# Cross-attention block: the last value chunk of two batches computed in one

### Which function is being tuned?

```
x = x + xattn(layernorm(x), ctx)        # the change acts here
    hidden = concat([ctx, latents], 1)              # 822 rows in each batch
    q = latents @ Wq.T ; k = hidden @ Wk.T ; v = hidden @ Wv.T    # 16 heads on 4 KV heads of 96
    attn = softmax(q k^T / sqrt(96)) ; out = (attn v) @ Wo.T
x = x + ffn(layernorm(x))               # a dense layer with a selected low rank
x = x + masks(layernorm(x), ctx)        # top 60 of the channels by ctx
x = x + routed_low_rank(layernorm(x))
```

### What does the change do?

The last 54 rows of a batch are all latents, which are known from the start. The chunk of an even batch now holds its own last 54 rows, ten columns of zeros, and the last 54 rows of the next batch at row 64; c16 is 64 columns wider for that. An odd batch makes no such chunk and reads rows 64 to 117 of the pair's. Its fillers are spread anew: 48 key units in slots 0 to 15, 32 value units in slots 16 to 29, the last 16 in slots 30 to 36. To find the room, the ring of context buffers goes from five to four, and that of the probabilities from four to three. Where a semaphore counted the chunk that is left out, its neighbour counts two.

```diff
+PAIR_ROW = 64
+NS_PAIR = (SC - 1) * P + PAIR_ROW + S_LAST
-CR, TR = 5, 3
+CR, TR = 4, 3
...
-        (c16,), _ = row(region_y, ("c16", [P, 2, J, NS], F16))
+        (c16,), _ = row(region_y, ("c16", [P, 2, J, NS_PAIR], F16))
...
-            ("p16", [P, 4, 2, GT], F16), ("o32", [P, GT], F32),
+            ("p16", [P, 3, 2, GT], F16), ("o32", [P, GT], F32),
...
-        def units_at(k):
+        def units_at(b, k):
+            if b % 2:
+                done = [3 * n if n < 16 else K_UNITS + round(32 * (n - 16) / 14) if n <= 30
+                        else 80 + round(16 * (n - 30) / (LAST - 30)) for n in (k, k + 1)]
+                return [u if u < K_UNITS + 3 * J // 2 else u + J // 2 for u in range(*done)]
...
+        def chunk_rows(at, c):
+            first = PAIR_ROW if c == SC - 1 and at % 2 else 0
+            return slice(first, first + chunk(c)[1])
+        def value_chunk(b, n):
+            c = V_ORDER[n]
+            if c == SC - 1:
+                return c, slice(c * P, NS_PAIR), NS_PAIR - c * P
+            return (c,) + chunk(c)
+        def parts_signalled(b, n):
+            return 2 if n == 2 and b % 2 else 1
...
+            def pair_latents(b):
+                for l in range(2):
+                    sp.dma_start(c16[:, l, :, NS_PAIR - S_LAST:NS_PAIR],
+                                 y_dram[l][:, :, (b + 2) * NQ - S_LAST:(b + 2) * NQ]).then_inc(lat_paired, 16)
...
             def value_hi(b, n):
+                c, _, w = value_chunk(b, n)
+                if c == SC - 1 and b % 2:
+                    return
                 acc_part(b, KB + n)
...
-                act.wait_ge(pv_step, s + 1)
-                nc.scalar.activation(p16[0:w, k % 4, 0, :], stp[0:w, 0:GT], ACT.Exp, scale=SCALE).then_inc(exp_done, 1)
+                act.wait_ge(pv_step, s + 2)
+                nc.scalar.activation(p16[own, s % 3, 0, :], stp[own, 0:GT], ACT.Exp, scale=SCALE).then_inc(exp_done, 1)
...
             def value_unit(b, n, j0):
+                c, keys, w = value_chunk(b, n)
                 if j0 == 0:
                     pe.wait_ge(acc_evac, ACC2 + b * PER_B + (2, 2, 3, 3, 4)[n])
-                keys, w = chunk(V_ORDER[n])
+                    if c == SC - 1:
+                        pe.wait_ge(lat_paired, 32 * (b // 2) + 32)
```

More of the change, by code:

```diff
@@ L99, in build @@
         region_y = region_x + J * NT * 4
-        region_c = region_y + 2 * J * NS * 2
+        region_t = region_y + 2 * J * NS * 2
+        region_c = region_y + 2 * J * NS_PAIR * 2
         (x,), _ = row(region_x, ("x", [P, J, NT], F32))
@@ L152, in build @@
         (edge, band, wr32, wr16, ones16, mix_sum, route_sum), at = row(
-            region_c, ("edge", [P, 2 * EDGE + P], F32), ("band", [P, 2, 3, P], F32), ("wr32", [P, J, EH], F32),
+            region_t, ("edge", [P, 2 * EDGE + P], F32), ("band", [P, 2, 3, P], F32), ("wr32", [P, J, EH], F32),
             ("wr16", [P, 2, J, EH + 1], F16), ("ones16", [P, P], F16), ("mix_sum", [P, 1], F32),
             ("route_sum", [P, EH], F32))
-        assert at <= region_c + 2 * NT * 4
+        assert at <= region_t + 2 * NT * 4
         (maps, sf, z, zc, zs, att), at = row(
-            region_c + 2 * NT * 4, ("maps", [P, 2, 2, J + 2, NB], F32), ("sf", [P, 2, NH_TOK], F32),
+            region_t + 2 * NT * 4, ("maps", [P, 2, 2, J + 2, NB], F32), ("sf", [P, 2, NH_TOK], F32),
             ("z", [P, 2, J * NB], F32), ("zc", [P, 2, J * NB], F32), ("zs", [P, 6, 2], F32), ("att", [P, 2, J, NB], F32))
-        assert at <= region_c + 6 * NT * 4
-        (oT,), at = row(region_c, ("oT", [P, 2, QB, NH_TOK], F16))
-        assert at <= region_c + 6 * NT * 4
+        assert at <= region_t + 6 * NT * 4
+        (oT,), at = row(region_t, ("oT", [P, 2, QB, NH_TOK], F16))
+        assert at <= region_t + 6 * NT * 4
         (w32_c, w16_c, acc_s3, acc_q3), region_sq = row(
-            region_c + 6 * NT * 4, ("w32_c", [P, 2, J, P], F32), ("w16_c", [P, 2, 2, J, P], F16),
+            region_t + 6 * NT * 4, ("w32_c", [P, 2, J, P], F32), ("w16_c", [P, 2, 2, J, P], F16),
             ("acc_s3", [P, NT], F32), ("acc_q3", [P, NT], F32))
@@ L223, in build @@
         o_evac, ohi_done, olo_done = sem("o_evac"), sem("ohi_done"), sem("olo_done")
-        set_done = sem("set_done")
+        set_done, lat_paired = sem("set_done"), sem("lat_paired")
         bad_step, bad_summed = sem("bad_step"), sem("bad_summed")
@@ L538, in _ @@
                 load_c(g + CR)
+            pair_latents(0)
             store_q(QB - 1, 1)
@@ L584, in loads @@
                         load_latents(b + 1)
+                        if b % 2:
+                            pair_latents(b + 1)
                     if k in EARLY_C and b < NB - 1:
@@ L720, in chunk_lo @@
                 s = slot(at, k)
-                w = chunk(k % SC)[1]
+                own = slice(0, chunk_rows(at, k % SC).stop)
                 pool.wait_ge(exp_done, 2 * s + 4)
-                nc.gpsimd.tensor_tensor(p16[0:w, k % 4, 1, :], p32[0:w, k % 2, :], p16[0:w, k % 4, 0, :],
+                nc.gpsimd.tensor_tensor(p16[own, s % 3, 1, :], p32[own, k % 2, :], p16[own, s % 3, 0, :],
                                         ALU.subtract).then_inc(plo_done, 1)
@@ L955, in value_hi @@
             def value_hi(b, n):
+                c, _, w = value_chunk(b, n)
+                if c == SC - 1 and b % 2:
+                    return
                 acc_part(b, KB + n)
-                c = V_ORDER[n]
-                w = chunk(c)[1]
                 if not isinstance(b, int) or b > 0:
@@ L961, in value_hi @@
                 nc.scalar.activation(v16[0:w, 0, c, :, 0:HD], heads_of(acc[0:w, V_BANK[n], 0:KD]), ACT.Copy,
-                                     scale=1.0 / WS).then_inc(acc_hi, 1)
+                                     scale=1.0 / WS).then_inc(acc_hi, parts_signalled(b, n))
             def context_hi(b, j):
@@ L976, in chunk_exp @@
                 s = slot(at, k)
-                w = chunk(k % SC)[1]
+                own = chunk_rows(at, k % SC)
                 act.wait_ge(st_done, s + 2)
                 act.wait_ge(plo_done, s + 1)
-                nc.scalar.activation(p32[0:w, k % 2, :], stp[0:w, 0:GT], ACT.Exp, scale=SCALE).then_inc(exp_done, 1)
-                act.wait_ge(pv_step, s + 1)
-                nc.scalar.activation(p16[0:w, k % 4, 0, :], stp[0:w, 0:GT], ACT.Exp, scale=SCALE).then_inc(exp_done, 1)
+                nc.scalar.activation(p32[own, k % 2, :], stp[own, 0:GT], ACT.Exp, scale=SCALE).then_inc(exp_done, 1)
+                act.wait_ge(pv_step, s + 2)
+                nc.scalar.activation(p16[own, s % 3, 0, :], stp[own, 0:GT], ACT.Exp, scale=SCALE).then_inc(exp_done, 1)
             def out_keep(at, kv):
@@ L1327, in value_unit @@
                 if j0 == J - 2:
-                    mm.then_inc(acc_done, 1)
+                    mm.then_inc(acc_done, parts_signalled(b, n))
             def value_final(b, u):
@@ L1385, in keys_scores @@
                 for rows, l, r in ((HD + G, 0, 0), (HD, 1, 0), (HD, 0, 1)):
-                    mm = nc.tensor.matmul(stp[0:w, 0:GT], kT[odd][0:rows, l, kv, keys],
+                    mm = nc.tensor.matmul(stp[chunk_rows(at, c), 0:GT], kT[odd][0:rows, l, kv, keys],
                                           q16[odd][0:rows, r, heads, :].rearrange("p h t -> p (h t)"),
@@ L1393, in weighted_values @@
                 kv, c = k // SC, k % SC
-                w = chunk(c)[1]
+                own = chunk_rows(at, c)
                 if kv == 0:
@@ L1400, in weighted_values @@
                 for l, r in HI_LO:
-                    mm = nc.tensor.matmul(pvo[0:HD + 1, 0:GT], v16[0:w, l, c, kv, :],
-                                          p16[0:w, k % 4, r, :], start=(c == 0 and (l, r) == (0, 0)),
+                    mm = nc.tensor.matmul(pvo[0:HD + 1, 0:GT], v16[own, l, c, kv, :],
+                                          p16[own, s % 3, r, :], start=(c == 0 and (l, r) == (0, 0)),
                                           stop=(c == SC - 1 and l == 1))
@@ L1447, in phase2 @@
                     mine = at is not None and k < SLOTS
-                    units = list(units_at(k)) if b is not None else []
+                    units = list(units_at(b, k)) if b is not None else []
                     outs = list(out_units_at(k)) if b is None else []
@@ L1901, in value_lo @@
             def value_lo(b, n):
+                c, _, w = value_chunk(b, n)
+                if c == SC - 1 and b % 2:
+                    return
                 dve.wait_ge(acc_hi, ACC2 + b * PER_B + KB + n + 1)
-                c = V_ORDER[n]
-                w = chunk(c)[1]
                 split_lo(v16[0:w, 1, c, :, 0:HD], heads_of(acc[0:w, V_BANK[n], 0:KD]), v16[0:w, 0, c, :, 0:HD], 1.0 / WS)\
-                    .then_inc(acc_evac, 1)
+                    .then_inc(acc_evac, parts_signalled(b, n))
             def head_peak(at, h):
@@ L1959, in phase2 @@
                             nc.vector.memset(t, value).then_inc(set_done, 1)
```

(5 more changed lines are left out.)

### What did one profiled run look like?

The page is one execution under the profiler, slowest core; times in us unless marked ns, Lnnn a source line. Parts: engine busy times, 40 slices in busy tenths (PEclk is TensorE's granted clock), DMA queues, the critical chain, the costliest instruction groups (busy, mean ns, idle before and its releaser), DMA issues. The chain is left out here.

```text
span 2211.4 us, 32608 instructions
## 1 busy us (share of the span) xinstructions
PE 2033.6 (92%) x11700; PEld 1165.1 (53%) x11700; DVE 1688.1 (76%) x4501; ACT 729.6 (33%) x1473; POOL 686.4 (31%) x630
## 2 busy tenths in 40 slices
PE   6989999999999999999999999989979999998177
PEld 3555555555555555555555555545545555554023
DVE  7887797887888868978878878769577664566765
ACT  5222203224224223242232242223353332344681
POOL 4200203224224333242242242212243230233591
PEclk8999999999999999999999999999989999999588
DMA  6554435234324323342252232256243333332002
GB/s 270 190 198 158 148 95 152 70 73 135 72 65 132 77 77 117 75 136 84 62 147 61 70 104 77 54 204 207 87 134 113 107 133 138 112 119 91 1 0 119
DMA packets 143417, 246.88 MB, mean 112 GB/s; under 512 B 69602, under 2 KB 94306, under 8 KB 136802
## 3 DMA queue, kind: packets, MB, share of 16 engines
q1 hardware_dynamic: 138660, 236.75, 34.0%
q0 software_dynamic: 4608, 8.20, 1.5%
HBM read 208.60 MB, written 26.21 MB: 106 GB/s over the span
## 5 line engine op out<-in xcount | busy, mean ns | idle before, releaser
L1816 DVE TENSOR_SCALAR_CACHE_REDUCE over<-t,best 128x622 f16<-128x622 f32 x640 | 521.7, 852 | 0.9
L1312 PE MATMUL acc<-c,wkv 128*128 128x411 f16 x2304 | 428.6, 339 | 4.7 <-DMA c<-latent_split 3.7
L723 POOL TENSOR_TENSOR p<-p,p 128x400 f16<-128x400 f32 (+1 forms) x224 | 217.0, 969 | 676.8 <-ACT p L982 676.4
L1325 PE MATMUL acc<-wkv,c 128*128 128x384 f16 (+1 forms) x1920 | 345.4, 333 | 0.0
L980 ACT ACTIVATE p<-stp 128x400 f32<-128x400 f32 (+1 forms) x224 | 112.5, 502 | 651.4 <-PE stp L1386 648.6
L1312 PEld LDWEIGHTS acc<-c,wkv 128*128 128x128 f16 x2304 | 222.8, 98 | 183.2 <-issue 11.9
L1546 PE MATMUL acc<-y_tok,w_c 128*128 128x400 f16 x1536 | 269.2, 335 | 3.9 <-DVE w_c L1753 3.9
L1325 PEld LDWEIGHTS acc<-wkv,c 128*128 128x128 f16 (+1 forms) x1920 | 188.9, 101 | 130.5 <-issue 15.2
L1546 PEld LDWEIGHTS acc<-y_tok,w_c 128*128 128x128 f16 x1536 | 150.2, 98 | 117.2 <-DVE w_c L1753 5.1
L1911 DVE TENSOR_REDUCE head_max<-sco 100x1 f32<-100x822 f32 x128 | 129.3, 1010 | 69.9 <-PE sco L1366 69.4
L1251 PE MATMUL acc<-y,w 128*128 128x400 f16 x960 | 165.7, 336 | 7.6 <-DVE w L1753 6.8
(11 more groups left out here) (277 smaller groups left out, 2899.4 us busy)
## 6 DMA issues: line engine op xcount, KB each, us to landing
t<-ctx SPq DMA_DIRECT2D x64, 722.0 KB, 4.4
c<-ctx SPq DMA_DIRECT2D x128, 361.0 KB, 3.8
w_c<-w SPq DMA_DIRECT2D x32, 1024.0 KB, 4.8
w_a<-wo SPq DMA_DIRECT2D x32, 768.0 KB, 4.5
w<-wq SPq DMA_DIRECT2D x12, 1024.0 KB, 7.5
x<-x SPq DMA_DIRECT2D x4, 1600.0 KB, 11.8
latent_split<-y SPq DMA_DIRECT2D x2, 3200.0 KB, 15.4
out<-x SPq DMA_DIRECT2D x16, 400.0 KB, 2.6
```

Source lines behind the costliest of these rows:

```text
L723: nc.gpsimd.tensor_tensor(p16[0:w, k % 4, 1, :], p32[0:w, k % 2, :], p16[0:w, k % 4, 0, :], ALU.subtract).then_inc(plo_done, 1)
L1312: mm = nc.tensor.matmul(acc[:, K_BANK[m] + h, 0:SH], wkv[:, l, j, m * P:(m + 1) * P], c16[:, r, j, half(h, SH)], start=(j == 0 and l == 0 ...
L1325: mm = nc.tensor.matmul(acc[0:w, V_BANK[n], 0:KD], c16[:, l, j, keys], wkv[:, r, j, KD:2 * KD], start=(j == 0 and (l, r) == (0, 0)), stop= ...
L1816: nc.vector.tensor_scalar(over[:, side, :], t32[:, 2 * (q % TR) + side, NQ:NC], lst[:, side, probe:probe + 1], None, ALU.is_gt, ALU.add, a ...
```

### How fast was the old version?

| what | before |
|---|---|
| median of 3 runs | 2208.57 us (2205.17 to 2209.43) |
| profiled execution | 2213.31 us |
| its span | 2211.4 us |
| PE busy | 2033.6 us, 92% |
| DVE busy | 1688.1 us, 76% |
| ACT, POOL busy | 729.6 us, 686.4 us |

### What was expected?

The prediction took phase 2 to be bounded by TensorE and summed 2208.57 - 32 (matmuls that leave) + 8 (VectorE) + 3 (context ring) = about 2187 us, range 2175 to 2203.

### Faster or slower?

Change in run time: -0.33%.

The changed kernel took 2203.27 us (median of 16 runs, 2195.78 to 2210.09); the kernel before, in 16 runs beside them, 2210.28 us. The ratio is 0.9967, 95% interval 0.9955 to 0.9979: 7 us faster, where some 21 were forecast (2208.57 to 2187). The profiled execution's span is 2202.8 us, against 2211.4.

What follows compares the result with a forecast made beforehand.

Steps and rivals of the forecast that it cites:

- The work that leaves, 32 us: Odd passes of phase 2: 192 value matmuls leave TensorE, 8 us in each odd pass, 32 us in all.
- VectorE takes back 1 to 3 us in an odd pass, 8 us in all: Value slots of odd passes: TensorE waits for VectorE's search work, giving back 1 to 3 us per pass, 8 in all.
- The context ring of four costs 3 us at the turns from pass to pass: Seven turns between passes: context loads wait for a later split, 0 to 1 us at each turn, 3 us in sum.
- The probability ring costs nothing: Attention: the product freeing a probability buffer precedes, in TensorE's order, the scores the exponential reads; cost 0.
- The forecast's way to the other side: Ring of four starves key units some 5 us every turn, VectorE returns nothing of 8 us: about 2220 us; slower 0.06.

### Why the prediction came out wrong

An odd pass is one that makes the keys and values of batch 1, 3, 5 or 7; its slots 16 to 26 hold most of the value products.

**The work that leaves, 32 us: right.** The forecast took 48 matmuls at 0.167 us out of each of four odd passes, and counted nothing for the wider chunk in the even ones. With VectorE's search counting over half of its columns in both kernels, the pass of batch 7, in which TensorE had no wait above 0.3 us in slots 16 to 26, went from 148.8 to 140.7 us. Four times 8.1 us are 32.4. The even passes took 466.3 us in sum with the wider chunk, 467.3 before.

**VectorE takes back 1 to 3 us in an odd pass, 8 us in all: the mechanism was right, the size was not.** This is the step that failed most, and the main cause of the outcome: in place of 8 us some 18 of the 32.4 went back. By one trace of each kernel the four odd passes gained 14.7 us (615.0 to 600.3), so 17.7 are missing, and they are missing in slots 16 to 26. There TensorE's waits for VectorE grew from 12.8 to 24.7 us; the other 6 us are matmuls that ran slower behind the waits, where the granted clock fell.

The forecast saw that VectorE was loaded and that TensorE already waited; it did not follow which result TensorE asks for and what stands ahead of it in VectorE's list. In slot 25 of the pass of batch 3 TensorE waits 3.33 us, 2.21 before, for a normalising that stands behind a value eviction and two search levels of 2.4 and 3.1 us. The eviction waits for ScalarE, and ScalarE for TensorE's scores of slot 24. So this chain, 8.05 us before and 8.64 after, starts at TensorE's own scores and holds no filler matmuls: taking fillers out does not shorten it. The unit taken out of slot 25 was lost to the longer wait: the slot took 8.56 us before and 8.49 after.

That VectorE's search is the cause was shown by halving its count in both kernels: the odd passes then gained 22.1 us instead of 14.7, and the pass without waits the full 8.1. What was still missing went with waits for VectorE, which grew from 3.3 to 11.4 us in these slots. Halving takes work off VectorE and out of the way of the results at once, so it does not tell VectorE's total from its order. With the search levels moved out of three slots ahead of the waits, VectorE was busy 37.94 of 51.19 us in slots 16 to 26 of the pass of batch 3, and TensorE waited at other results; the odd passes of the changed kernel then took 612.3 us instead of 600.3. Whether another order of that list gives the rest back is open.

Of VectorE the Trainium skill says in "TensorE: Matmul & The Clock Gate", section "Architectural detail: the array is 16× 32×32, not 1× 128×128", that its queue is strictly first in, first out. The trace agrees: in that pass the normalising started at 796.46 us, behind the levels that began at 791.03 and 793.39.

**The context ring of four costs 3 us at the turns from pass to pass: wrong in place and size.** At the turns it cost nothing; the end of every pass took 26.4 us with five buffers and with four, though ScalarE waited 65.5 us for context loads instead of 29.5. The loss fell in the first pass, which the sum did not contain: there VectorE splits its share of the sixteen blocks before its first search level, and the first key eviction stands behind these levels. With the smaller rings alone and no paired chunk, the pipeline began at 370.9 us instead of 363.3, and the kernel was slower by 0.31% (ratio 1.0013 to 1.0049). The chain is ring, ScalarE, VectorE's splits, its search levels, the key eviction behind them, and TensorE's single wait of 8.2 us, 1.0 before. In the changed kernel that wait was 8.5 us; with the transfer that brings the next batch's 54 rows issued behind the context loads instead of among them, 6.2 stayed.

**The probability ring costs nothing: nothing speaks against it.** It was not run by itself, but with both rings smaller the odd passes took 613.3 us in sum, 615.0 before.

The sum, with what was measured: 2210.3 - 32.4 + 17.7 + 7.0 = 2202.6 us; the kernel took 2203.3. The 17.7 is the rest of 32.4 beside the 14.7 of the traces, so the sum shows only that no other large term is left. That it closes so well is in part luck: in the trace of the changed kernel with only that transfer moved, the odd passes took 604.1 us and not 600.3.

The forecast's way to the other side does not add up as it is worded: 5 us at each of seven turns and no gain in the odd passes give 2244 us (2208.6 + 35), and its 2220 comes out only with VectorE's loss left at 8 us. The turns cost nothing, so it did not come.

### What carries over to other kernels?

When work leaves the engine that bounds a pipeline, the gain is what the next engine can follow: look in its list, in order, for the results that the first engine asks for, and for the background work that stands ahead of each. Over half of this gain went that way, although the other engine was busy only 82% of the seven passes and its waits looked small (3.7 us in slots 16 to 26 of the pass of batch 3). A buffer that is taken from a ring may be paid for where the ring is first filled: here the first pass lost 7 us, and the steady turns showed nothing.

### What did the runs show of the hardware?

A wait of TensorE cost more than its length, since the clock fell behind it. Small stretches around the wait in slot 25 of the pass of batch 3 in the changed kernel, first ahead of the wait, then the wait, then the two behind it; the column after the engines is the granted clock:

```profile
788.50:793.10 4.60, 4.60 (x34) 3.18 (x32) 2.69 (x11) 1.28 (x3) 0.95 (x1) 1.00 0.01 2
793.20:797.10 3.90, 0.64 (x4) 0.16 (x2) 3.75 (x14) 1.33 (x4) 0.94 (x1) 1.00 0.00 0
797.20:798.90 1.70, 1.70 (x6) 0.87 (x7) 0.83 (x1) 0.39 (x1) 0.00 (x0) 0.50 0.03 10
799.00:801.60 2.60, 2.60 (x12) 1.43 (x11) 2.50 (x9) 0.00 (x0) 0.00 (x0) 0.69 0.00 0
```

Behind the wait of 3.33 us the clock was 0.50, that is 1.2 GHz, and the twelve value matmuls took 3.49 us; in the slot before, twelve took 2.12. So this wait cost some 1.4 us more than itself in these matmuls alone. The kernel before paid there too: eighteen took 4.58 us behind its wait of 2.21, and 3.09 where the clock was 1.00. In slot 18 of the same pass a wait of 1.97 us stood with a mean clock of 0.76, and the slot took 7.15 us; before the change the wait was 1.51 us, the clock 1.00 and the slot 5.98 us, with a filler unit more in it. This lower clock is the part of the lost gain that no list of waits shows. The same page of the Trainium skill, "TensorE: Matmul & The Clock Gate", section "What's actually happening", states that the gate has two levels, 1.2 and 2.4 GHz; the 0.50 and the 1.00 agree.

Passes of the same instructions differed by up to 3.7 us between two traces (the pass of batch 5 took 151.6 us in the changed kernel, 155.3 us with only the first transfer of the next batch's rows issued later), with a wait in slot 23 of 0.22 us in the one and 2.38 us in the other. What made VectorE late there in one execution was not followed.
